# Another common order of units, and other PSUM banks for them, in a decoder layer on one core

### What is the reference?

```python
def split_heads(y): return transpose(y.reshape(b, t, 16, 16), (0, 2, 1, 3))
# self-attention
q, k, v = (split_heads(x @ W + bias) for W, bias in ((Wq, bq), (Wk, bk), (Wv, bv)))
att = einsum('bhqd,bhkd->bhqk', q, k) / sqrt(16)
att = softmax(where(tril(ones((t, t))), att, -inf), axis=-1)
a = einsum('bhqk,bhkd->bhqd', att, v).transpose(0, 2, 1, 3).reshape(b, t, 256) @ Wo + bo
x = layernorm(x + a)
# cross-attention to ctx (4, 64, 256); True in the mask becomes -1e9
s = where(mask, -1e9, einsum('bhqd,bhkd->bhqk', heads(x @ w_q.T), heads(ctx @ w_k.T)) / sqrt(16))
x = layernorm(x + merged(softmax(s) @ heads(ctx @ w_v.T)) @ w_o.T)
# feed-forward, inner width 1024
def act_quant(x): s = 127 / clip(max|x| over the last axis, 1e-5); return clip(round(x * s), -128, 127) / s
def weight_quant(w): s = 1 / clip(mean|w|, 1e-5); return clip(round(w * s), -1, 1) / s
def bitlinear(x, w): return act_quant(x) @ weight_quant(w).T
x = layernorm(x + bitlinear(silu(bitlinear(x, w_gate)) * bitlinear(x, w_up), w_down))
```

### What was edited?

The string `ORDER` is another one. It holds the same number of each letter, so every unit and every instruction stays, with the same operands in SBUF. What differs is how the chains are merged, and the bank digits. Of the 704 units of `m` and of the scores in `a`, each on a pair of banks, the old string has 177 in banks 0-1, 62 in 1-2, 125 in 2-3, 122 in 3-4, 55 in 4-5 and 163 in 5-6; the new one has 238 in 0-1, 226 in 2-3, 232 in 4-5, and 8 in the other three. The tenth, quarter, half and nine tenths of the two strings hold nearly the same number of each letter (at half: 266 and 263 `a`, 201 and 203 `m`, 210 and 209 `p`).

```diff
@@ -39,44 +39,44 @@
 ORDER = (
-    "r01fr2sr3r45w6sfw0r1gsfr2r3sw4gfr5m01m23r6m45m01w2m34w5m01r6gm23gm01m45r6m23m01a45m23a01m56aa34w2m01a56am34w"
-    "2a01m56a34afosm01a23xr4w5a23oosaa34m12a56fr0fafm34a56gm12m34fgoa56aom01m23m01w4m23wa56m01r4m23o56a01asoa01or"
-    "34m56a12woam34m01a56om23a01offm45a23m01a56m34fxo12owm56a34m01w2r56a34m01oa56m12a34m56m01wr2a34a56m01oaa23a01"
...
-    "34a56aa01a23pm45poam01pooa56om34p12p0a56p3grr4gapa01pm23o56pom01pm34p56p2p0a56aom34a12a56p0xpaa12m56a34ooorp"
-    "pr0m12pp34m56p0gbp12m34o56p0p1ppp2a34a56p0p1p2p34om56m01a34p2a56m34m01p2ra56a34pom01tea56m23om01pa45m23aoa01"
-    "m56p34oa12m56m34p0am12m56m34p0a12m56pa34op0p1aa23a45p6om23aa45a01p6m23a45opp6p0p1p2oa34m56r0grgp1m34p15o34oa"
...
-    "a56op2p0opa34pa56o12oea34a56oa01a23oa45p01a23oaa56a01ap4a23a56p0paa12p4p3p5p6pa01ooap2p4p0obop1oo56p3u12p35u"
-    "0v12p34uup05p23v4u23p01p56vu4vp23uv01p56u4u2v3uu0u1p56vu4v2v3vu05v4v2p3u04v6p2v35u01pv24u01pu56v23pu01ppv45v"
-    "23u6upv01up45v2vup3p6p0vuvp1up4p5p2p3vp6p0upu01pppp6p4u5u2vpvppu3u0u1pu6p45p2p1v23uuupppupu6p01p4v5p2v3u6p4v"
-    "2upv0uv1pv6vuuu45ppp23vvvv0v1p6p45u23vvp0p1pvu6vv45u2upv01v3v4vuvttt"
+    "r01r6sr5r01sr6sr5r6sgw3r5w6m01gm23m45r6m01gw3gm45m01r6fm23w5m01m23w6fm01m45r3w2fm01a45w6r3m01a45fffacm23m01a"
+    "45w6a23afm45fa01oa23afm01a45m23a45aa01m45m23w6m01wfa45om23saa45ooa01m23or6m45m01axa23fwfm45a23saa01a23m45r6r"
+    "01ao23om45wom01a23m45oa01m23a45xow6a01m23a45m01oga23m45o01om23wa45a01oa23a45m01oaa23m01a45gm23m01am45oom23a0"
...
+    "oa23a45ppapp6p1a23a45ar0pa23pm45oom01prpa23om45aor6o01p23p5p6a01m23a45m01aa23a45goapa23m01a45pppop23m45p6p1a"
+    "p0a45oopoa23pppp01p6ro45m23oa45m01p23p6m45p3ppp6a01a45p6p3p2p01oca45m01p6m23p5pa01a23gm45oa01pm23r6m01a45aa2"
+    "3ora45am01p23om45a01m23p6a01m23p5pp6tp3aa01p2a45ap6a01m45opea23m01oooa45p6p3a01p2a45p6o01a23p6gm45p02m45r6m4"
...
+    "5ooa01op6p5ta01o23poa45a01a23a45poa01a23ooaa01p45a23oaa01a45p6aa01ea23p5pp6p3p2oaoboop6o01pu01p6p5p3p2u1p6v2"
+    "3p04uuv6vu23p01p24p01vu6p01up23v45u6u1p23up45v6u5vu3p01v6v5u3p2vu04v6v3p2u04v6pv02u45pv02u45u01pv23u01v23v45"
+    "u6ppuv01v6pup01p6vuvvp5p3up2p1up0p6p5up3p2pu23pvppp1p6pu5u3u6vpu2pvpu5u1p34p6p5v01uuuppuppp56p3p2v1u0p3u2v0p"
+    "uv6v5v3puppv2p01up6vp45vuvvv3v2u01p6p5vu34vvvpv01u6u5uv01pv6v5vuttvt"
 )
```

More of the change, by code:

```diff
@@ L41 @@
 ORDER = (
-    "r01fr2sr3r45w6sfw0r1gsfr2r3sw4gfr5m01m23r6m45m01w2m34w5m01r6gm23gm01m45r6m23m01a45m23a01m56aa34w2m01a56am34w"
-    "2a01m56a34afosm01a23xr4w5a23oosaa34m12a56fr0fafm34a56gm12m34fgoa56aom01m23m01w4m23wa56m01r4m23o56a01asoa01or"
-    "34m56a12woam34m01a56om23a01offm45a23m01a56m34fxo12owm56a34m01w2r56a34m01oa56m12a34m56m01wr2a34a56m01oaa23a01"
-    "m45aoa23m01a56aw4w2m56a01a34aosw2m01a56a34ooom56oa12rm34w0a56gm12o34oom56wm01a23r4m56a23a01w4m56a23oa01xa45m"
-    "23w6m01om23aa45a01am23a56w4a01m56aa23oa01rm34aa56ggm12m34m56r0m12m34a56ooaooa12a34m56w0m12o34m56oawra01a23oa"
@@ L57 @@
-    "pr0m12pp34m56p0gbp12m34o56p0p1ppp2a34a56p0p1p2p34om56m01a34p2a56m34m01p2ra56a34pom01tea56m23om01pa45m23aoa01"
-    "m56p34oa12m56m34p0am12m56m34p0a12m56pa34op0p1aa23a45p6om23aa45a01p6m23a45opp6p0p1p2oa34m56r0grgp1m34p15o34oa"
-    "34p01p25m01r4p01p23p56a01m34oa56rp12a34op56a01m23p45m01oa23m56am01p4p2a56a01aa34popm56a12am34a56m01oa56am23p"
-    "m45pa01r6oopm23pa01oam45r6p23a01m45a23am56a01p4m23p0bo56p1m23p4m56p0p1p2p3p4p0a56m12poaa34a01ppgpp2p5apoa34a"
-    "01ppm56ar2m34a01pp56p2p0m34pa12aa56ooa01gm23ppm45r6pop01ap2p3a45p0pa12o56r34m12ooppaxpop34m56a01p2p34a56m01p"
@@ new lines @@
+    "01ao23om45wom01a23m45oa01m23a45xow6a01m23a45m01oga23m45o01om23wa45a01oa23a45m01oaa23m01a45gm23m01am45oom23a0"
+    "1w6oa45m01aa23w6m45soa01r23am45r6m01ooa23m45w6a01o23m45sa01om23a45m01w6a23a45m01oa23m01a45ga23m01a45m23oam01"
+    "wa45oa23aa01oa45rm23am01a45a23w6am45a23m01w6a45gam23om01m45m23r6m01oom23oa45m01rw6a23o45w6am01a23a45oaa23m45"
+    "a01m23goom01awa45oa23aa01m45r6rm01m23a45aw6a01om45m23a01w6w5o01oaa23m45a01w6em23eaa01m45oa23m01ooogm45xa23o0"
+    "1m45a23p01om23m45bm01p6p5a01a23a45opm01m23r6m01pa45a23om45rp01m23m45p6m01m23p5pp6p1p0a23bgaop6gm45a01pr3p6p5"
@@ new lines @@
+    "a01p2p6aa34a01op6m01p24arm01r6m01ra23p45p02p45r6p45a01p23m01aa45op23p01a45om23p01om45a23m01p6m23oa01m45p6o01"
+    "a23a45oa01goa23pm45rm01r6a23m45a01ppaoa23pa45paprom01m23r6a01a45oaa01m23a45p01m45aom23p6m01m45p3p2om01oop6m4"
+    "5gp3o01p2p6p5p3p2a01gpa34m56apr2ppgp1p0a34a56opm12aa34a56pppar0p45a23p6p1oa45apa23a01m45ppr6pam01p23p5p6a23a"
+    "01m45ooop6aa23a01po45aoa23oopa01ppm23p45p6m01p23r45p6p3papp01otoa45a23m01p6xo45m01ea23p6a23pa01a45oa23om01a4"
+    "5a23pa01m45oam23p45m01a23m45p6m01m23p5pp6p1p0a23op6aa23pm45ba01am23a01r45p6p1p0a23oap6a23m45a01op6oom01p24om"
@@ new lines @@
+    "01r6m01p23p04rp23r6a23p01p45xm01a23p45rp01o23om45p01om23a01m45p6m01m23a45p6a01a23gopa45pa01am23m45a23m01m45a"
+    "23apoa01a23aa45poa01pm23paa45m01r6m23oom01p45m23a01m45p6m23op1gm45ap0m23orp6m45p1p0m23p6o45p1p0a23p6m45a01pa"
+    "oa23a45ppapp6p1a23a45ar0pa23pm45oom01prpa23om45aor6o01p23p5p6a01m23a45m01aa23a45goapa23m01a45pppop23m45p6p1a"
+    "p0a45oopoa23pppp01p6ro45m23oa45m01p23p6m45p3ppp6a01a45p6p3p2p01oca45m01p6m23p5pa01a23gm45oa01pm23r6m01a45aa2"
+    "3ora45am01p23om45a01m23p6a01m23p5pp6tp3aa01p2a45ap6a01m45opea23m01oooa45p6p3a01p2a45p6o01a23p6gm45p02m45r6m4"
@@ new lines @@
+    "5p01p24rbp01op01m23p45m01a23p45a01p23om45p01m23om45a01p6m01a23am45p6a01m23a45poapa01a23m45r6am01a23m45a23gom"
+    "01paa23oa45pm23opaopm01m45rr6a23ga01m45p23m01om45m23p6p1r0p5p6p1m23m45p6ap0o23p1p6p5m23a01ooa45aa23a01appppp"
+    "6m45a23ga01ap6oopa45pppop23p6p1pr0a45par6ppo23p45p1p6a23m45a01ap6a23m01pa45r23oaa45a23pm01om45oppp23m01p6om4"
+    "5m23xp01p6a45p1ppp23oa45a01m23p6p5o01pa23oa45a01om23pa45oa01am23a45om01a23p45am01om23r45m01p6m23m01p5pp6p3p2"
+    "a01a45oaa01p6m45pa23m01aoa23a45tp6p1p0a23p6m45r1ep6m23bop04rm23r6p01rp24p01r6op01p23a45o01op23a01gp45a23m01p"
@@ new lines @@
+    "45orm23a45m01p6m23a45m01p6a23m01a45poaa23pm01a45aoa23a45oam23a01a45m01aga45pa23pr6m01apm23m45oa01opom23oa45m"
+    "01ap23m45a01a23rp6m01m23m45p1p0ap6p3o12m45p0p6gp2p3p5a01oa23aa45ppppp6p1m23poa45oaa01oa23poppp45p6p1am23r6a0"
+    "1a45pppapgp23p6o01p5oa01p6a45aa23pa01pom45ppom23p01op6om45a23p01p6m45ro23oa01m45p6ppp3a01a45p6p3p2p01cooa01m"
+    "45p6a01m23p5a01pa23apr6tm01a23a45aoa23m01a45m23m01aa45oa45p23aom01m45a23p6em01m23ba45p6pp5p3p2oa01p6oroa45m2"
+    "3m01pr6ro23a45p1p6p0a23p5om23a01a45p6op02a45oogp01p24p01r6p01a23ap45m01a23p45a01p23aa45m01a23p45oam23m45m01p"
@@ new lines @@
+    "6p5a01a23grpoaa01m23a45pr6aa01m45a23om01aopa23oa45apr6a01o23a45oopm01m45aga23opa01m45p23aom01a45m23m01oa45p6"
+    "p3m45p2m01o45p6p3ap2m01m45p6p3p2a01p6a45oapom23a01a45ppapp6m01a45oa23p6a45pa01pppm23r6p01op5oa23p6a01o45opa2"
+    "3pm45oppp01p6p3a45p6a01ga23ppopm45opap01m23p6a45m23p01p6a45am23a01p6m45a01ppp23oatm01a45ea23p6p5apa23a01om45"
+    "apa23a01ar6a01m23a45aom01a45oom23p45o01om23m45p6m01m23p5pp6p1p0a23aop6a23m45oopa01am23a45p6p1oa23p5ap6a01o23"
+    "a45aa01p6m45p02m45ooa45p01ap24p01a01p23p45m01a23op45oop01a23a45p01o23om45a23bm01p6p5a01a23oa45oa01pm23pa45ao"
@@ new lines @@
+    "a01a23am45pa01a45apa23a01am45pom01m23a45oa01m45pp23a01om45oop6m01p3m45o01p2p6m45p3p1p2p6p5p3a01popa45ppp6p3m"
+    "01poa23a45pm01ppp23op6p5pa01a23a45pppp01p6ap3p2opa45m23a01apoppp01a45p6op01a23aa45p6p1a23papp6a45a01p6p3p2p4"
+    "5ooa01op6p5ta01o23poa45a01a23a45poa01a23ooaa01p45a23oaa01a45p6aa01ea23p5pp6p3p2oaoboop6o01pu01p6p5p3p2u1p6v2"
+    "3p04uuv6vu23p01p24p01vu6p01up23v45u6u1p23up45v6u5vu3p01v6v5u3p2vu04v6v3p2u04v6pv02u45pv02u45u01pv23u01v23v45"
+    "u6ppuv01v6pup01p6vuvvp5p3up2p1up0p6p5up3p2pu23pvppp1p6pu5u3u6vpu2pvpu5u1p34p6p5v01uuuppuppp56p3p2v1u0p3u2v0p"
```

### What does the profiler show before the change?

The page is one execution under the profiler, slowest core; times in us unless marked ns, Lnnn a source line. Parts: engine busy times, 40 slices in busy tenths (PEclk is TensorE's granted clock), DMA queues, the critical chain, the costliest instruction groups (busy, mean ns, idle before and its releaser), DMA issues.

```text
span 878.6 us, 22273 instructions
## 1 busy us (share of the span) xinstructions
PE 827.6 (94%) x8451; PEld 397.0 (45%) x8451; DVE 674.8 (77%) x1185; ACT 601.2 (68%) x790; POOL 382.3 (44%) x618
## 2 busy tenths in 40 slices
PE   7889999899999999999999999999999999999885
PEld 4534445343554434534464343543535443445533
DVE  5988788558986699986997479865888858836688
ACT  4569875358865688556776669567686569974486
POOL 6640374445342167632534456352424404343345
PEclk9999999999999999999999999999999999999999
DMA  6651232210220013230031111122110200010001
GB/s 204 165 156 52 47 103 70 49 48 19 70 66 22 2 50 80 82 77 1 5 95 38 48 50 26 44 56 72 33 43 3 61 2 26 2 49 1 2 1 49
DMA packets 51176, 45.46 MB, mean 52 GB/s; under 512 B 11138, under 2 KB 49794, under 8 KB 51074
## 3 DMA queue, kind: packets, MB, share of 16 engines
q1 hardware_dynamic: 47298, 39.31, 16.3%
q0 software_dynamic: 1536, 3.15, 1.4%
q10 hardware_dynamic: 2240, 1.58, 0.7%
HBM read 14.49 MB, written 4.19 MB: 21 GB/s over the span
## 4 chain that ended last, share of the span: by engine, by line
PE 71%; DVE 14%; ACT 5%; issue 5%; POOL 3%; ACTq 1%; POOLq 0%; DVEq 0%
PE ps L1051 13%; PE ps L1036 13%; PE ps L824 9%; PE ps L1010 7%; PE ps L984 5%; DVE shift L1385 5%; PE ps L849 4%; PE ps L916 3%; PE ps L994 3%; PE ps L799 2%; PE ps L945 2%; PE ps L926 2%; ACT probs L1173 2%; PE ps L940 2%; PE ps L813 1%
## 5 line engine op out<-in xcount | busy, mean ns | idle before, releaser
L1173 ACT ACTIVATE probs<-ps 128x1024 f32<-128x1024 f32 (+3 forms) x384 | 298.5, 810 | 130.2 <-PE ps L1036 123.3
L1385 DVE TENSOR_REDUCE shift<-ps 128x2 f32<-128x1024 f32 (+2 forms) x224 | 249.4, 1144 | 37.6 <-PE ps L1010 21.9
L1036 PE MATMUL ps<-q_stack,k_stack 64*128 64x512 bf16 (+3 forms) x1536 | 178.4, 326 | 8.5 <-DVE shift L1385 3.4
L708 POOL TENSOR_SCALAR_AFFINE_SELECT probs<-probs 128x512 f32<-128x512 f32 x128 | 82.0, 644 | 214.5 <-ACT probs L1173 214.0
L1051 PE MATMUL ps<-probs,v_aug 128*32 128x512 f32 (+3 forms) x1536 | 158.2, 497 | 0.2 <-ACT probs L1173 0.2
L1010 PE MATMUL ps<-k_stack,q_stack 64*128 64x512 bf16 (+3 forms) x768 | 118.5, 327 | 8.5 <-DVE shift L1385 3.2
L1385 DVE TENSOR_REDUCE shift_h<-ps 128x4 bf16<-128x512 f32 (+2 forms) x96 | 98.0, 1045 | 28.4 <-PE ps L1017 27.7
L1036 PEld LDWEIGHTS ps<-q_stack,k_stack 64*128 64x128 bf16 x1536 | 54.6, 94 | 114.9 <-issue 38.3
L1010 PEld LDWEIGHTS ps<-k_stack,q_stack 64*128 64x128 bf16 x768 | 39.7, 94 | 102.4 <-issue 38.6
L1298 DVE TENSOR_REDUCE shift<-ps 128x8 bf16<-128x512 f32 x64 | 40.4, 684 | 22.9 <-PE ps L926 22.6
L1051 PEld LDWEIGHTS ps<-probs,v_aug 128*32 128x32 f32 x1536 | 34.0, 108 | 46.3 <-issue 34.5
(11 more groups left out here) (209 smaller groups left out, 1442.1 us busy)
## 6 DMA issues: line engine op xcount, KB each, us to landing
q_stack<-part_sb SPq DMA_DIRECT2D x168, 64.0 KB, 2.1
k_stack<-part_sb SPq DMA_DIRECT2D x144, 64.0 KB, 2.0
xt<-in_x SPq DMA_DIRECT2D x8, 512.0 KB, 3.9
out_x<-xt SPq DMA_DIRECT2D x7, 512.0 KB, 3.0
k_stack<-part_sb POOLq DMA_DIRECT2D x48, 64.0 KB, 2.9
x_next<-in_x SPq DMA_DIRECT2D x6, 512.0 KB, 4.5
q_stack<-shiftT SPq DMA_DIRECT2D x128, 1.0 KB
q_stack<-part_sb ACTq DMA_DIRECT2D x24, 64.0 KB, 2.8
```

The source lines that it names most:

```text
L708: pool.affine_select(out=blk, in_=blk, compare_op=ALU.is_ge, fill=0.0, base=0, pattern=[[0, HG], [1, P]], channel_multiplier=-1).then_inc( ...
L1036: mm = pe.matmul(ps[:, u.banks[i], 0:BANK - off], k_stack[rows, part, h, kb * P:(kb + 1) * P], q_stack[rows, part, c, h, off:BANK], start= ...
L1173: act.activation(probs_of(b, n)[:, 2 * p:2 * p + 2, :], pair(u)[:, :, 0:BANK - off], ACT.Exp).then_inc(probs_ready, 1)
L1385: dve.tensor_reduce(to[:, :, pairs[0]:pairs[-1] + 1, qb % TH], pair(u)[:, :, 0:len(pairs) * w].rearrange("p j (h w) -> p j h w", w=w), AX. ...
```

### How fast was the old version?

| | before |
|---|---|
| median of 3 runs | 880.33 us (880.22 to 881.14) |
| the profiled execution: time, span | 880.33 us, 878.6 us |
| TensorE matmuls busy (PE) | 827.6 us, 94% of the span |
| VectorE busy (DVE) | 674.8 us, 77% |
| ScalarE busy (ACT) | 601.2 us, 68% |
| GpSimd busy (POOL) | 382.3 us, 44% |
| granted TensorE clock, mean | 0.994 of full speed |
| share of TensorE in the chain that ended last | 71% |

### What was expected?

The prediction took TensorE to bound the kernel nearly everywhere. From 880.3 us it added 3.4 us for fixed pairs, took off 1 us for later weight loads and left the tail at zero: 882.7, about 882.5 us, range 871 to 894 us.

### Faster or slower?

Run time went up by 1.2%.

| | before | after |
|---|---|---|
| median | 880.74 us (880.22 to 882.59, 4 runs) | 892.93 us (890.99 to 893.99, 4 runs) |
| ratio | | 1.0124, 95% interval 1.0104 to 1.0144 |
| span of the profiled execution | 878.6 us | 890.5 us |
| TensorE busy, idle (span less busy) | 827.6, 51.0 us | 831.7, 58.8 us |
| granted TensorE clock, mean | 0.994 | 0.994 |

A forecast was written before the change was run, and what follows sets the result against it.

The forecast's parts named there:

- The work stays, and only the waits of TensorE can move: Whole kernel: every instruction stays, so 827.6 us of TensorE work stay and only its waits change.
- VectorE and ScalarE have no slack to make up for a late bank: Score and maxima waits: these engines, busy 674.8 and 601.2 us, can't make up for a bank coming back late.
- The fixed pairs cost 3.4 us: Before score and maxima matmuls: less freedom of banks lengthens 17.0 us of waits by a fifth, 3.4 us.
- The later loads of the feed-forward weights give back 1 us in the opening: First 22 us: weights loaded behind the first moves may return 1 us of 5.7 us without work.
- The new interleaving: Last chains: sign unknown, left at zero; the strongest opposing case gained about 6 us, reaching 874 us; chance of faster 0.38.
- The banks as such: Score pairs: any neighbouring banks before, nearly all in 0-1, 2-3 or 4-5 after; this lost freedom carried the 3.4 us.

The follow-up runs named there:

- first set: Four kernels, old or new merge with fixed or free pairs, banks dealt by estimated durations, against the kernel before: 905.39 to 912.42 us.
- second set: Old merge with free or fixed pairs, new merge with free pairs, banks dealt by measured release times, against the kernel before: 883.45, 887.65 and 890.93 us.
- first dealing: Banks dealt by estimates of when they come free; with old merge and free pairs 905.39 us, against 881.18 us for the kernel before.

### Why the direction was right and the size was not

The main cause of the 12.2 us is the new merge of the chains, at 5.0 to 7.5 us; the new banks bring the rest. Most of the loss lies ahead of the tail. With the new merge and its banks up to unit 1725 of the order (767.8 us before) and the old order from there, the kernel took 892.0 us, 10.0 us above the kernel before; with only the stretch behind that unit taken from the new string it took 885.1 us, 3.1 us above. With any two neighbouring banks allowed as a pair in both, and the banks dealt out by the times at which a profile shows them coming free, the new merge took 890.9 us and the old one 883.5 us: 7.5 us for the merge. With fixed pairs (nearly all in banks 0-1, 2-3 and 4-5) in both, the new merge (the changed kernel, 1.24% above the kernel before) took some 5 us more than the old one (0.67% above). The wait that grew most is TensorE's for ScalarE's exponentials, 3.6 us before and 10.4 us after; it is 10.1 us with the new merge and free pairs, and 5.3 us with the old merge and fixed pairs. It is a mark and not the whole loss: all idle time of TensorE up to unit 1725 grew by only 3.6 us, and the old merge with banks dealt by estimated durations waits 9.6 us for the exponentials too.

The measured time lies inside the forecast range of 871 to 894 us, near its upper end. That is owed to the width of the range; the sum behind the forecast had a rise of 2.2 us where 12.2 us were measured, and slower was given a chance of 0.50.

Point by point:

- **The work stays, and only the waits of TensorE can move.** Right in the main: of the 11.9 us between the profiled spans 7.8 us are idle time of TensorE (51.0 to 58.8 us). Its busy time, which was to stay, rose by 4.1 us (827.6 to 831.7 us), and no run shows why. One projection in a stretch at half clock took 1.6 us longer, but the profile before has such a stretch elsewhere.
- **VectorE and ScalarE have no slack to make up for a late bank.** The rows don't say that: they were busy 77% and 68% of the span, and 514.8 and 457.2 of the 660 us in the long middle. Time left over on an engine doesn't tell whether single results come late, and waits for both engines are in both profiles.
- **The fixed pairs cost 3.4 us, a fifth of the 17.0 us of waits ahead of the score and maxima matmuls.** The fifth was a guess, and that the size held in one pair of kernels is luck: 4.2 us with the old merge (887.65 against 883.45 us, banks dealt by measured times), but 7.0 and -1.2 us with the banks dealt by estimated durations. The waits of these two groups in the changed kernel grew by 3.3 us, to 20.3 us, but for another reason in part: what ended most of them went from VectorE's maxima to the exponentials.
- **The later loads of the feed-forward weights give back 1 us in the opening.** It didn't show: the first maxima began at 25.7 us after and 24.0 us before, nearly all of it the stretch at half clock, and the idle time of the first 22 us went from 5.7 to 6.1 us.
- **The new interleaving was left at zero.** This is the step that failed; it measured 5.0 to 7.5 us. The strings were compared by how many units of each kind they had taken at a tenth, a quarter, a half, and found equal; that says nothing of the few units between an exponential or a cast and the matmul that needs its bank or its rows. Those distances are what a merge sets. For the tail the prediction named the interleaving and left it at nothing: merge and banks together cost 3.1 us there. For the stretch ahead of it there was no term at all, and merge and banks together cost 10.0 us.
- **The banks as such.** The prediction took the rule of pairs for the decision. Which allowed bank a unit gets weighs more: the old merge with free pairs, its banks dealt out by estimated durations, took 905.4 us, 24.2 us above before; dealt out by the times at which they came free in the profile, it took 883.5 us.

The Trainium skill (Perfetto Trace Analysis, Matmuls) says that independent groups of matmuls should rotate through different PSUM banks, so that the eviction of one overlaps the matmuls of the next. No kernel here goes without rotating, so the runs don't test that. They show that it isn't enough: all of these kernels rotate through the same seven banks, and two of them, with the same old merge and the same rule of free pairs, lie 21.9 us apart (905.4 and 883.5 us).

Open stays which letters of the new merge cost the time, and whether they do so by bringing exponentials and their successors too close; no run took them apart below the two halves. How much the fixed pairs add on top of the new merge isn't settled either: 1.0113 and 1.0124 can't be told apart.

### What carries over to other kernels?

In a statically ordered kernel that is 94% busy on one engine, judge a new order at equal work (when has each kernel finished the same set of units) and by who releases the busy engine's small waits, with all of its idle time beside them; shares of busy time and counts by kind look the same while it loses 1.2 us in 100 (9.5 in 768). Deal out buffers by the release times of a trace and not by estimated durations, and keep a control with the new dealing and the old order, since the dealing can cost more than what is to be tested. Where two orders have taken the same units, join them there: two spliced kernels tell which half pays.

### What did the runs show of the hardware that wasn't expected?

A stretch of half clock of 3.4 us turned up in the first 22 us of some profiles (granted clock of that window 0.92: the changed kernel, the old merge with fixed pairs dealt by measured times, the new order with the old tail, and all of the first set but the new merge with free pairs) and not of others (1.00: the kernel before, the two with free pairs of the second set, the old order with the new tail, the new merge with free pairs of the first set). In the changed kernel it fell on the first projection, 3.54 instead of 1.98 us, behind the same warm-up transposes and a shorter idle time than before (2.33 against 2.88 us). Another such stretch lies at the same place in all eleven profiles: the granted clock of the window from 165 to 182 us is 0.90 in each, after 20 us at full clock in which TensorE was busy for 16.2 to 20.0 us.

The profiles of all nine experiments lack the records of 26 gate and up matmuls (8425 of 8451); the weight loads are all there. Idle times of TensorE in those profiles are too long by some of that and are compared only with each other: 55.8 us for the old merge with free pairs by measured times (880.1 - 824.3), 72.3 us for the same by the first dealing (903.3 - 831.0).
